# 8-bit gated layer: rounding on ScalarE, float32 transposes, the norm's weight on GpSimd, PSUM banks reassigned

**Profiler page.** How to read it: one execution, slowest core, us unless ns; L and a number is a source line. 1 busy time by engine, 2 the same in 40 slices (tenths; PEclk the granted TensorE clock), 3 DMA queues, 4 the chain that set the end, 5 groups by cost and what they waited for, 6 DMA issues and landing times. The chain is left out here.

```text
span 2298.1 us, 42233 instructions
## 1 busy us (share of the span) xinstructions
PE 1964.0 (85%) x13247; PEld 1209.8 (53%) x13333; DVE 1788.6 (78%) x4005; ACT 1382.0 (60%) x3523; POOL 1170.5 (51%) x1397
## 2 busy tenths in 40 slices
PE   5999888999589999999999997499478566888878
PEld 3444455666256777676777775366244233333335
DVE  4899767575579999998999886766587698788855
ACT  0777721454278888888888887133166655477753
POOL 3444201442588888888888775132774112333310
PEclk7899979999799999999999999599599876799989
DMA  5576420776220000000000000542698301477610
GB/s 146 146 179 177 124 81 18 245 246 213 63 46 18 21 20 20 19 22 18 20 20 20 11 3 1 198 147 74 192 251 224 107 21 33 113 190 186 169 49 37
DMA packets 258180, 223.18 MB, mean 97 GB/s; under 512 B 36585, under 2 KB 237900, under 8 KB 257708
## 3 DMA queue, kind: packets, MB, share of 16 engines
q1 hardware_dynamic: 234668, 178.72, 28.0%
q0 software_dynamic: 12240, 32.39, 5.5%
q10 hardware_dynamic: 11056, 9.38, 1.3%
HBM read 141.98 MB, written 79.32 MB: 96 GB/s over the span
## 5 line engine op out<-in xcount | busy, mean ns | idle before, releaser
L3270 PE MATMUL bank<-f_w,f_zc 128*128 128x512 bf16 x1074 | 266.8, 383 | 26.3 <-DVE f_zc L3378 18.4
L3590 POOL TENSOR_TENSOR f_hr<-f_hr,half_pow 128x4 f32<-128x4 f32 x192 | 246.1, 1282 | 84.9 <-DVE f_hr L3387 84.8
L965 ACT ACTIVATE a_PT<-bank 128x512 f32<-128x512 f32 x384 | 214.2, 604 | 82.2 <-PE bank L719 77.7
L851 DVE TENSOR_REDUCE a_nm<-bank 128x2 f32<-128x512 f32 x384 | 242.8, 683 | 24.4 <-PE bank L712 18.2
L712 PE MATMUL bank<-a_stack_k,a_stack_q 57*128 57x256 bf16 (+1 forms) x768 | 164.3, 298 | 83.8 <-DVE a_nm L851 46.7
L3482 ACT ACTIVATE f_Pm<-bank,f_nmax 128x128 f32<-128x128 f32 x512 | 182.5, 383 | 73.7 <-DVE f_nmax L3402 73.6
L3270 PEld LDWEIGHTS bank<-f_w,f_zc 128*128 128x128 bf16 x1152 | 112.4, 99 | 121.8 <-issue 25.6
L965 ACT ACTIVATE f_w<-bank 128x512 f32<-128x512 f32 x256 | 141.4, 600 | 46.9 <-PE bank L719 36.3
L851 DVE TENSOR_REDUCE f_w<-bank 128x2 f32<-128x512 f32 x256 | 162.5, 682 | 8.6 <-PE bank L712 7.1
L3397 DVE TENSOR_TENSOR f_raw<-bank,f_hr 128x512 f32<-128x512 f32 x192 | 131.5, 685 | 42.8 <-POOL f_hr L3590 42.8
L3579 POOL TENSOR_TENSOR f_cf<-f_cbr,f_cmr 128x516 f32<-128x516 bf16 x128 | 156.9, 1226 | 12.6 <-DVE f_cb L3427 11.0
(11 more groups left out here) (410 smaller groups left out, 5108.4 us busy)
## 6 DMA issues: line engine op xcount, KB each, us to landing
o<-a_sums SPq DMA_DIRECT2D x32, 512.0 KB
cut<-a_parts SPq DMA_DIRECT2D x64, 192.0 KB
cut<-a_parts SPq DMA_DIRECT2D x96, 128.0 KB
m_w<-in_w SPq DMA_DIRECT2D x32, 368.0 KB
moe_out<-m_oe ACTq DMA_DIRECT2D x32, 256.0 KB
cut<-f_w SPq DMA_DIRECT2D x32, 192.0 KB, 3.5
cut<-f_w SPq DMA_DIRECT2D x48, 128.0 KB, 2.7
f_w<-cut SPq DMA_DIRECT2D x32, 192.0 KB, 3.6
```

Source lines behind the costliest of these rows:

```text
L851: v.tensor_reduce(self.nm[:, g % 2, :, at % self.J, at // self.J], self.k.bank[h % 3][:, :].rearrange("p (n m) -> p n m", n=2), AX.X, ALU. ...
L965: a.activation(self.PT[:, h % 8, :, :].rearrange("p m n -> p (m n)"), self.k.bank[3 + h % 3][:, :], ACT.Exp).then_inc(self.a_exp.sem, 1)
L3270: x = t.matmul(ps[:, :], self.zc[:, b % 2, j, c_, :], self.fp8.w3[:, m, c_, at:at + BANK], start=(m == 0 and c_ == 0), stop=(m == 2 and c_ ...
L3590: g.tensor_tensor(f, f, self.k.half_pow[:, 0:self.HPB], ALU.pow).then_inc(self.g_hr.sem, 1)
```

**Old kernel.**

| | before |
|---|---|
| median of three executions | 2301.07 us (2299.93 to 2303.12) |
| the profiled execution, and its span | 2299.93 us, 2298.1 us |
| stretch 1855 to 1953 us (98 us): busy PE, DVE, ACT, POOL | 59.57, 89.01, 55.20, 19.69 us |
| granted TensorE clock in that stretch | 0.71 |
| the same in 1795 to 1855 us and 1953 to 1990 us | 0.73, 0.54 |
| eight bf16 transposes of one step (L2578), in two steps | 0.61 us, 1.03 us |
| eight down matmuls of one step (L2608), in two steps | 1.05 us, 1.89 us |
| GpSimd product 128x512 float32 of another stage (L3584) | 1036 ns |

**Task.**

```python
def activation_quant(x, num_bits=8):
    qn, qp = -2 ** (num_bits - 1), 2 ** (num_bits - 1) - 1
    s = qp / jnp.clip(jnp.max(jnp.abs(x), axis=-1, keepdims=True), EPS, None)
    return jnp.clip(jnp.round(x * s), qn, qp) / s
def rms_norm(x, weight, eps=1e-06):
    return weight * (x * jax.lax.rsqrt(jnp.mean(x * x, axis=-1, keepdims=True) + eps))
def layer(x):      # x: 2048 rows of 256, after a layer norm; weights are rounded to -1, 0, 1 times a scale
    h = jax.nn.silu(bit_linear(x, w_gate)) * bit_linear(x, w_up)       # 2048 x 1024
    return bit_linear(rms_norm(h, ln_weight), w_down)                  # added to the residual
# bit_linear(x, w) multiplies activation_quant(x) by the rounded weight
```

**Modification.** ScalarE's scaling of the normalised input and of the hidden values now adds 12582912 in the same instruction, which rounds to an integer in float32; VectorE's two passes on each (add and minimum, maximum and subtract) are gone, and with them the bf16 copies. TensorE transposes the float32 values, constant included, and ScalarE's copy from PSUM subtracts the constant and writes bf16. The norm's factor is folded into the scale, and the weight is multiplied in by GpSimd. The float32 hidden tile takes banks 6 and 7, the input bank 5, and the head of the next attention layer now uses bank 4, which the down matmul also uses; it advances four steps for each step of the stage in place of three.

```diff
-    HEAD_BANK = 5
+    HEAD_BANK = 4
-    TAIL, HEAD_FROM, HEAD = 5, 7, 3
+    TAIL, HEAD_FROM, HEAD = 5, 7, 4
...
     def pe(self, t):
             if b_dn is not None:
+                for what, at in beside:
+                    done = (self.after.a_V, at + 1) if what == "V" else (self.after.v_m, self.after.by_dve[what, at] + 1)
+                    t.wait_ge(done[0].sem, done[0].at(done[1]))
+                beside = []
                 self.down(t, b_dn)
...
             for s in self.head(n):
+                for use in self.after.side(s):
+                    if b_dn is not None:
+                        t.wait_ge(self.v_dn.sem, self.v_dn.at(b_dn + 1))
+                    beside.append(use)
                 self.after.pe_step(t, s)
...
     def hidden_T(self, t, b):
-        pt = self.k.bank[7][:, :].bitcast(BF16)
+        pt = self.k.two_banks(3)
         for c_ in range(self.IC):
-            x = t.transpose(pt[:, c_ * P:(c_ + 1) * P], self.hq[:, b % 2, c_ * P:(c_ + 1) * P], self.k.ident16[:, :])
+            x = t.transpose(pt[:, c_ * P:(c_ + 1) * P], self.h[:, b % 4, c_ * P:(c_ + 1) * P], self.k.ident[:, :])
...
     def dve(self, v):
-            if b_xr is not None:
-                self.to_integer(v, self.xn[:, b_xr % 2, :], b_xr, self.a_rx)
-                self.within(v, self.xn[:, b_xr % 2, :], self.xq[:, b_xr % 2, :], b_xr, self.p_xT, self.v_xq)
             if b_q is not None:
+                v.wait_ge(self.g_y.sem, self.g_y.at(b_q + 1))
                 self.largest(v, self.h[:, b_q % 4, :], b_q, 7)
...
-            if b_hr is not None:
-                self.to_integer(v, self.h[:, b_hr % 4, :], b_hr, self.a_rh)
...
-            if b_hr is not None:
-                self.within(v, self.h[:, b_hr % 4, :], self.hq[:, b_hr % 2, :], b_hr, self.p_hT, self.v_hq)
...
-            if b_nm is not None:
...
-                c.mark(v.scalar_tensor_tensor(x, x, sc[:, b_nm, 6:7], self.lnw[:, :], ALU.mult, ALU.mult))
...
     def act(self, a):
-                a.copy(self.xqT[:, b_xr % 3, :], self.k.bank[6][:, 0:P].bitcast(BF16)).then_inc(self.a_xT.sem, 1)
+                a.activation(self.xqT[:, b_xr % 3, :], self.turned_x(), ACT.Identity, bias=self.magic[:, 1:2]).then_inc(self.a_xT.sem, 1)
...
-                a.activation(x, x, ACT.Copy, scale=sc[:, b_q, 8:9]).then_inc(self.a_rh.sem, 1)
+                a.activation(x, x, ACT.Identity, bias=self.magic[:, 0:1], scale=sc[:, b_q, 8:9]).then_inc(self.a_rh.sem, 1)
...
-                a.copy(self.hqT[:, b_hr % 2, :], self.k.bank[7][:, :].bitcast(BF16)).then_inc(self.a_hT.sem, 1)
+                a.activation(self.hqT[:, b_hr % 2, :], self.k.two_banks(3), ACT.Identity, bias=self.magic[:, 1:2]).then_inc(self.a_hT.sem, 1)
...
     def pool(self, g):
+                g.wait_ge(self.a_sq.sem, self.a_sq.at(b_nm + 1))
+                g.tensor_tensor(x, x, self.lnw[:, :], ALU.mult).then_inc(self.g_y.sem, 1)
```

More of the change, by code:

```diff
@@ L2509, in allocate @@
         self.stats, self.mv = s("stats", [P, B, 6]), s("mv", [P, B, 4])
-        self.xq, self.xqT = s("xq", [P, 2, D], BF16), s("xqT", [P, 3, D], BF16)
-        self.sc = s("sc", [P, B, 12])
+        self.xqT = s("xqT", [P, 3, D], BF16)
+        self.sc, self.magic = s("sc", [P, B, 12]), s("magic", [P, 2])
         self.sil, self.h = s("sil", [P, 2, BANK]), s("h", [P, 4, I])
-        self.hq, self.hqT = s("hq", [P, 2, I], BF16), s("hqT", [P, 2, I], BF16)
+        self.hqT = s("hqT", [P, 2, I], BF16)
         self.signals()
@@ L2519, in signals @@
         self.v_var, self.g_pow = claim("v_var", B), claim("g_rstd", B)
-        self.v_rx, self.a_rx, self.v_xq, self.p_xT, self.a_xT = (claim(n, B) for n in ("b_v_rx", "b_a_rx", "b_v_xq", "p_tr", "a_T"))
+        self.v_rx, self.a_rx, self.p_xT, self.a_xT = (claim(n, B) for n in ("b_v_rx", "b_a_rx", "p_tr", "a_T"))
         self.p_ua, self.p_ub, self.a_sil, self.v_h = (claim(n, 2 * B) for n in ("p_ua", "p_ub", "a_sg", "v_h"))
-        self.a_sq, self.v_ms, self.g_ms = (claim(n, B) for n in ("b_a_sq", "b_v_ms", "b_g_ms"))
-        self.v_rh, self.a_rh, self.v_hq, self.p_hT, self.a_hT = (claim(n, B) for n in ("b_v_rh", "b_a_rh", "b_v_hq", "b_p_hT", "b_a_hT"))
+        self.a_sq, self.v_ms, self.g_ms, self.g_y = (claim(n, B) for n in ("b_a_sq", "b_v_ms", "b_g_ms", "b_g_y"))
+        self.v_rh, self.a_rh, self.p_hT, self.a_hT = (claim(n, B) for n in ("b_v_rh", "b_a_rh", "b_p_hT", "b_a_hT"))
+        self.v_magic = claim("b_v_magic", 2)
         self.p_dn, self.v_dn = claim("p_dn", B), claim("v_dn", B)
@@ L2569, in pe, with turned_x @@
             for s in self.head(n):
+                for use in self.after.side(s):
+                    if b_dn is not None:
+                        t.wait_ge(self.v_dn.sem, self.v_dn.at(b_dn + 1))
+                    beside.append(use)
                 self.after.pe_step(t, s)
     def hidden_T(self, t, b):
-        t.wait_ge(self.v_hq.sem, self.v_hq.at(b + 1))
+        t.wait_ge(self.a_rh.sem, self.a_rh.at(b + 1))
         if b:
             t.wait_ge(self.a_hT.sem, self.a_hT.at(b))
-        pt = self.k.bank[7][:, :].bitcast(BF16)
+        pt = self.k.two_banks(3)
         for c_ in range(self.IC):
-            x = t.transpose(pt[:, c_ * P:(c_ + 1) * P], self.hq[:, b % 2, c_ * P:(c_ + 1) * P], self.k.ident16[:, :])
+            x = t.transpose(pt[:, c_ * P:(c_ + 1) * P], self.h[:, b % 4, c_ * P:(c_ + 1) * P], self.k.ident[:, :])
         x.then_inc(self.p_hT.sem, 1)
     def input_T(self, t, b):
-        t.wait_ge(self.v_xq.sem, self.v_xq.at(b + 1))
+        t.wait_ge(self.a_rx.sem, self.a_rx.at(b + 1))
         if b:
             t.wait_ge(self.a_xT.sem, self.a_xT.at(b))
-        pt = self.k.bank[6][:, 0:P].bitcast(BF16)
         for c_ in range(DC):
-            x = t.transpose(pt[:, c_ * P:(c_ + 1) * P], self.xq[:, b % 2, c_ * P:(c_ + 1) * P], self.k.ident16[:, :])
+            x = t.transpose(self.turned_x()[:, c_ * P:(c_ + 1) * P], self.xn[:, b % 2, c_ * P:(c_ + 1) * P], self.k.ident[:, :])
         x.then_inc(self.p_xT.sem, 1)
+    def turned_x(self):
+        return self.k.bank[5][:, 0:D]
     def hidden(self, t, b, n):
@@ L2615, in dve @@
         k, c, X, sc, wm = self.k, self.k.dve, self.k.X, self.sc, self.ternary.m
+        v.memset(self.magic[:, 0:1], TO_INT).then_inc(self.v_magic.sem, 1)
+        v.memset(self.magic[:, 1:2], -TO_INT).then_inc(self.v_magic.sem, 1)
         for n, (b_in, b_xr, b_hid, b_nm, b_q, b_hr, b_dn) in enumerate(self.steps()):
@@ L2633, in dve @@
             if b_q is not None:
-                self.scale(v, b_q, 7)
+                v.wait_ge(self.g_ms.sem, self.g_ms.at(b_q + 1))
+                c.after()
+                c.mark(v.tensor_scalar(sc[:, b_q, 7:8], sc[:, b_q, 7:8], sc[:, b_q, 6:7], EPS, ALU.mult, ALU.max))
             if b_hid is not None:
@@ L2637, in dve @@
             if b_q is not None:
-                self.inverse(v, b_q, 7, self.v_rh)
+                c.after()
+                c.mark(v.reciprocal(sc[:, b_q, 8:9], sc[:, b_q, 7:8]))
+                c.mark(v.tensor_scalar(sc[:, b_q, 9:10], sc[:, b_q, 7:8], wm[:, 2:3], 1.0 / 127.0, ALU.mult, ALU.mult))
+                c.after()
+                v.tensor_scalar(sc[:, b_q, 8:9], sc[:, b_q, 8:9], sc[:, b_q, 6:7], 127.0, ALU.mult, ALU.mult).then_inc(self.v_rh.sem, 1)
             if b_dn is not None:
@@ L2648, in dve @@
                 v.wait_ge(self.g_pow.sem, self.g_pow.at(b_in + 1))
+                if b_in >= 2:
+                    v.wait_ge(self.p_xT.sem, self.p_xT.at(b_in - 1))
                 c.mark(v.tensor_scalar(self.xn[:, b_in % 2, :], X[:, b_in, :], m[:, 0:1], m[:, 3:4], ALU.subtract, ALU.mult))
-            if b_hr is not None:
-                self.within(v, self.h[:, b_hr % 4, :], self.hq[:, b_hr % 2, :], b_hr, self.p_hT, self.v_hq)
             if b_hid is not None:
@@ L2655, in dve @@
                 self.largest(v, self.xn[:, b_in % 2, :], b_in, 0)
-            if b_q is not None:
-                c.mark(v.tensor_scalar(sc[:, b_q, 9:10], wm[:, 2:3], sc[:, b_q, 7:8], None, ALU.mult))
             if b_in is not None:
                 self.scale(v, b_in, 0)
-                self.inverse(v, b_in, 0, self.v_rx)
+                c.after()
                 c.mark(v.tensor_scalar(sc[:, b_in, 2:4], wm[:, 0:2], sc[:, b_in, 0:1], None, ALU.mult))
-            if b_nm is not None:
[L2663 to L2666, removed]
-                c.mark(v.scalar_tensor_tensor(x, x, sc[:, b_nm, 6:7], self.lnw[:, :], ALU.mult, ALU.mult))
+                v.reciprocal(sc[:, b_in, 1:2], sc[:, b_in, 0:1]).then_inc(self.v_rx.sem, 1)
             for t in self.tail(n):
@@ L2682, in scale @@
         self.k.dve.mark(v.tensor_scalar(m, m, EPS, 1.0 / 127.0, ALU.max, ALU.mult))
[L2684 to L2696, removed]
     def product(self, v, b, n):
@@ L2700, in product @@
         v.wait_ge(self.p_ub.sem, self.p_ub.at(2 * b + n + 1))
+        if b >= 4:
+            v.wait_ge(self.p_hT.sem, self.p_hT.at(b - 3))
```

(9 more changed lines are left out.)

**Estimate beforehand.** VectorE set the pace before, busy 89 of 98 us; afterwards a TensorE and ScalarE loop would. Mean steps falling from about 8.35 to 7.95 us save 6 us over 16 steps, giving 2295 us, range 2282 to 2308.

**Effect.** New time over old: 0.9928, so faster.

| | before | after |
|---|---|---|
| median of the executions | 2303.12 us (2299.93 to 2306.65, 5 runs) | 2288.36 us (2286.45 to 2289.56, 5 runs) |
| ratio to before | 1 | 0.9928, 95% interval 0.9907 to 0.9948 |
| span of the profiled execution, mean granted clock | 2298.1 us, 0.914 | 2284.3 us, 0.923 |

The change is worth 14.8 us. The two profiled executions differ by 13.8 us, and the stage accounts for nearly all of it: its last residual update starts at 1956.84 us before and at 1944.24 us after, 12.6 us earlier. The five executions of the kernel before differ by up to 6.7 us, those of the changed one by 3.1 us.

A forecast was written before the change was run, and what follows sets the result against it.

The forecast's parts named there:

- a mean step near 7.95 us. Over 16 steps that saves 6 us: In the changed stage, the mean step falls from about 8.35 us to near 7.95 us, saving 6 us over 16 steps.
- The sum for the loop: TensorE's matmuls and transposes, ScalarE's copies, handovers: 1.9 us TensorE idle, about 8.4 us at the old clock, 7.2 at full.
- VectorE stops setting the pace, and its 50 us do not come back: In the stage, VectorE loses some 3.2 us a step and needs about 5; the saving is 6 us, not 50.
- A loop through TensorE and ScalarE takes over: In each step, the down matmul waits for ScalarE's copy, fed by TensorE's transposes; about 8.4 us, 7.2 at full clock.
- GpSimd's product, about 2.1 us, fits: In each step, the weighting moved to GpSimd takes about 2.1 us and fits.
- TensorE's clock is granted more often: In the stage, a busier TensorE gets its clock granted somewhat more often, with a mean step near 7.95 us.
- The faster head brings little: The next layer's head ends earlier but brings little, since its first scores wait for the stage's end; no size given.
- The strongest way to the other side: Low clock in most steps (loop about 9.6 us), bank 4 waits: mean step 8.8 us, 2308 us; no chance of its own.

**Why the prediction was right in direction and half of the size.**

**The main cause of the gain is the end of the stage, where the pipeline runs empty.** The kernel took 14.8 us less, and the stage ended 12.6 us earlier. Measured between the starts of the tiles' residual updates, the last four steps took 25.24 us before and 15.61 us after, which is 9.6 us; the eleven steps ahead of them gave 1.5 us, and another 1.5 us was there before the first update, where two kernels with the same code up to that point differed by 2.5 us. At the end VectorE's order put the residual update of one tile, which waits for its down matmul, ahead of the two rounding passes of the next. So update, passes (1.87 us to the start of the transposes), transposes, copy and down matmul ran one after another, 6.00 us a tile. With the rounding done by ScalarE a step earlier, down matmul, transposes and copy are all that is left, 3.13 us a tile. Of the difference of 2.87 us, 1.87 us are VectorE's and 0.84 us the down matmul's, which ran at full clock instead of half.

Two runs show it from both sides. With only the last four tiles rounded the new way in the old kernel, those four steps fell to 16.57 us and the eleven ahead stayed. With only these four rounded the old way in the changed kernel, they went back to 24.60 us, and the whole kernel took 2306.86 us beside 2300.05 us of before. The whole-kernel times give the direction and not the size: the first of these runs was 0.24% faster than before (interval 0.5% faster to no difference) where its stage was 8.7 us shorter, and the second lost more than its 9.0 us. The clock of the last four steps moved with the rounding each time (0.51 before and 0.79 with four tiles the new way; 0.89 after and 0.57 with four the old way), so its share is not separated. Nor was the old rounding tried ahead of the update in VectorE's order, which would price the order by itself.

**The step that was wrong: "a mean step near 7.95 us. Over 16 steps that saves 6 us".** I spread one mean step over the whole stage, taking 8.35 us as the old one. Counted as the forecast did, from the first pair of products to the last, the mean step went from 8.32 to 8.14 us, 0.2 us less where 0.4 us was forecast. The stage has two kinds of step. In the eleven filled ones the mean between residual updates went from 9.02 to 8.89 us, 1.5 us in all. In the four draining ones it went from 6.31 to 3.90 us. The forecast saved too much in the filled steps and nothing in the drain; the two errors had opposite signs, so that 2295 us came within 7 us of 2288 us partly by luck. I had priced the drain at nothing, and never wrote down its serial chain, though it stood in the trace.

**The sum for the loop did not close either.** It had TensorE busy for 6.5 us of an 8.4 us step at a clock of 0.71, and standing still for 1.9 us. By my estimate from the same terms, with TensorE's part scaled by the clock, the step is about 6.5 us at full clock and about 11 us at half, not the 7.2 and 9.6 us that the forecast states. It also had no term for the work of the next layer's head. In two filled steps of the changed kernel, 11.1 us each where most took 6.9 to 8.5 us, VectorE waited 2.5 us for a factor from GpSimd, which stood behind 2.9 us of the head's passes.

**VectorE stops setting the pace, and its 50 us do not come back: right.** In the filled steps it was busy 96.0 of 99.25 us before and 72.9 of 97.75 us after, while these steps got only 1.5 us shorter.

**A loop through TensorE and ScalarE takes over: right, but not alone.** With the float32 transposes replaced by bf16 ones, and the rounding left out, the filled steps fell by 5.3 us and the last four by 2.0 us; the whole kernel's time did not confirm it. The idle time ahead of the down matmul is still led by the copy (17.0 of 22.4 us), with 5.3 us more of waits for reads of the bank that it now shares with the next layer's head.

**"GpSimd's product, about 2.1 us, fits": only in GpSimd's own time.** It took 2.35 us, and it holds up VectorE. The unchanged normalising pass went from 427 ns on average to 970 ns, and to 2550 ns at worst, and it stands ahead of the product that TensorE waits for. With the weighting back on VectorE the pass took at most 415 ns and the filled steps 92.64 us in place of 97.75. What of these 5 us the holding up costs stays open: TensorE's clock was 0.87 there in place of 0.83, and a variant in which the pass was still held up to 2671 ns also got 3.4 us shorter, at a clock of 0.89.

**TensorE's clock is granted more often: right.** It was 0.74 in the filled steps before and 0.83 after, and in the last four 0.51 and 0.89.

**The faster head brings little: in the old kernel it costs.** Four head steps at a time there, and nothing else, made the stage 3.1 us longer and the kernel 0.4% slower (interval 0.1 to 0.7%). What it does inside the changed kernel was not separated. The strongest way to the other side, a clock that stays low together with waits on the shared bank, did not come about: the waits did, the low clock did not.

**What to carry to other kernels.**

Price the fill and the drain of a software pipeline as serial chains of their own: a pass that is hidden or merely one of many in the filled steps can stand in full, tile after tile, in the last ones, and in this stage of 16 tiles the last four gave 9.6 of 12.6 us. In an engine's fixed order, look for work that is ready (the next tile's rounding) behind work that waits (this tile's residual update), since the waiting one passes its delay on. Before moving an elementwise pass to GpSimd, list VectorE's instructions that will run beside it with their form and where their operands lie, not only GpSimd's free time.

**What the runs showed of the hardware.**

Some of VectorE's instructions are held up beside a GpSimd product, depending on their form and on where their operands lie. In the changed kernel, in order of time:

```profile
1902.27 2.35 POOL L2760 TENSOR_TENSOR b_h<-b_h,a_sums 128x1024 f32<-128x1024 f32 x1
...
1902.96 0.47 DVE L2661 SCALAR_TENSOR_TENSOR X<-bank,b_sc,X 128x256 f32<-128x256 f32 x1
...
1903.35 1.43 DVE L2668 TENSOR_SCALAR a_sums<-X,b_mv 128x256 f32<-128x256 f32 x1
...
1904.70 0.74 DVE L2699 SCALAR_TENSOR_TENSOR b_h<-bank,b_sc,b_sil 128x512 f32<-128x512 f32 x1
...
1905.49 0.60 PE L2612 MATMUL bank<-w_gate_w,b_xqT 128*128 128x512 bf16 x2 [1.79 <-DVE b_h L2699]
```

The residual update, with one input in PSUM, runs in its usual 0.47 us inside GpSimd's 2.35 us. The pass on X, with everything in SBUF, needs about 0.41 us alone, and ends only after GpSimd's product has ended at 1904.62 us. Seven passes were held so, and each ended 0.15 us after the product beside it. The forms that were hit are one SBUF tensor with two scalars (up to 2550 ns), also when it is only 128x2 (1209 ns in two cases, 228 ns otherwise), and two SBUF inputs, one of them broadcast (up to 2671 ns, in the variant with the normalisation written so). Those that were not are one SBUF input with one in PSUM (the products, 737 to 752 ns in all 32, 13 of which ran partly or wholly beside GpSimd's), a 128x256 reduction from SBUF (409 and 410 ns in the two that lay wholly inside) and tensor-scalar operations on 128x1 (195 to 215 ns, beside the product or not). GpSimd's own product keeps 2347 to 2362 ns.

The Trainium skill, page "SBUF — State Buffer", section "SBUF: two separate sides", says that VectorE and GpSimd share one pair of SBUF ports under an exclusive lock, which a VectorE instruction takes in a two-port mode or, against a GpSimd instruction that reads SBUF, with two SBUF inputs; the one that starts first keeps the pair for its whole instruction, and the other is fully blocked. The trace agrees on the wait: a pass of 0.41 us took up to 2.55 us beside a product of 2.35 us, and the pass written with two SBUF inputs was hit as well. In which mode the pass ran, the trace does not show. It also does not settle who comes first: the longest pass started 0.05 us ahead of the product by the profile, whose times for GpSimd are rough, and waited all the same.

TensorE's clock differed between the two drains. Before, from 1932 to 1957 us, TensorE was busy 13.7 of 25 us and was granted 0.50 throughout, the lower of its two levels (1.2 and 2.4 GHz). After, from 1929 to 1945 us, it was busy 9.0 of 16 us and was granted 0.89, mostly the upper level. The busy shares are about equal (55 and 56%), so the share alone does not explain the difference; what does stays open.
